# The high part of relu's output from ScalarE's second read of the accumulator, in place of VectorE's cast

## What was changed

ScalarE runs relu a second time from PSUM and writes the high part itself, two more instructions of 128x256 for each of the 64 "up" jobs. VectorE's cast of 128x512 is gone. The bank counts as read only after the second pair, and the subtraction waits for both pairs.

```diff
-        x2h_done = sem("hidden_high_done")
+        x2f_done = sem("hidden_done")
...
                         e = nc.scalar.activation(x2f[:, n % 2, i * 256:(i + 1) * 256], ps[:, i * 256:(i + 1) * 256],
                                                  ACT.Relu, bias=bup[:, h:h + 1])
+                    e.then_inc(x2f_done, 1)
+                    for i in range(2):
+                        h = 2 * (n % 4) + i
+                        e = nc.scalar.activation(x2_hl[0][:, h, :], ps[:, i * 256:(i + 1) * 256],
+                                                 ACT.Relu, bias=bup[:, h:h + 1])
                     e.then_inc(taken["up"], 1)
...
             def hidden_low(c, label, job):
                 n = job[1]
-                dve.wait_ge(x2h_done, count(c, label, "up", n))
+                dve.wait_ge(x2f_done, count(c, label, "up", n))
+                dve.wait_ge(taken["up"], count(c, label, "up", n))
                 parts, src = hidden_parts(n)
                 V.tensor_tensor(parts[1], src, parts[0], ALU.subtract).then_inc(x2l_done, 1)
...
-                elif kind == "up":
-                    dve.wait_ge(taken["up"], count(c, label, kind, n))
-                    parts, src = hidden_parts(n)
-                    V.tensor_copy(parts[0], src).then_inc(x2h_done, 1)
...
                 elif kind == "up":
-                    pool.wait_ge(x2h_done, count(c, label, kind, n))
+                    held(pool, x2f_done, count(c, label, kind, n))
+                    pool.wait_ge(taken["up"], count(c, label, kind, n))
                     parts, src = hidden_parts(n)
                     G.tensor_tensor(parts[1], src, parts[0], ALU.subtract).then_inc(x2l_done, 1)
```

## What the kernel has to compute

```python
w_up = dequant4bit(w_up_q, w_up_scale).T                 # 256 x 1024
y1 = x1 @ w_up + b_up + x1 @ w_up_lora_a @ w_up_lora_b
x2 = jax.nn.relu(y1)                                     # 4096 rows x 1024
w_down = dequant4bit(w_down_q, w_down_scale).T
y2 = x2 @ w_down + b_down + x2 @ w_down_lora_a @ w_down_lora_b
...
x = x + _layernorm(_L0_ffn_ref(_layernorm(x, axis=-1), ...), axis=-1)
```

## The kernel as it stood

| | |
|---|---|
| median of 3 runs | 932.15 us (932.05 to 932.81) |
| profiled execution, its span | 934.0 us |
| TensorE matmul busy | 828.6 us (89%) |
| VectorE busy | 707.9 us (76%), 1493 instructions |
| ScalarE busy | 581.8 us (62%), 1297 instructions |
| GpSimd busy | 505.4 us (54%) |
| chain that ended last | PE 54%, DVE 21%, ACT 14%, issue 8% |

### One profiled run, no edit

One profiled execution on the slowest core, in us unless ns is written; L12 is line 12 of the kernel. 1 busy time (PEld: TensorE's weight loads), 2 busy tenths in 40 slices (PEclk: granted clock), 3 DMA queues, 4 the chain that ended last, 5 costly groups with the idle time before them and its releaser, 6 DMA issues.

```text
span 934.0 us, 19280 instructions
## 1 busy us (share of the span) xinstructions
PE 828.6 (89%) x6298; PEld 720.8 (77%) x6298; DVE 707.9 (76%) x1493; ACT 581.8 (62%) x1297; POOL 505.4 (54%) x555
## 2 busy tenths in 40 slices
PE   4688999899889998899898998899988999979866
PEld 3566787699767977789776997679877898769866
DVE  5777788887788677887688767887778877886644
ACT  3665676766767666676566667676666766765432
POOL 2464336755567554685467555665546845665320
PEclk9989999999999999999999999999999999999869
DMA  6110300000100101000100001001010011000100
GB/s 174 46 49 1 98 24 1 1 25 20 58 1 1 42 2 58 1 12 31 59 1 1 24 20 58 1 1 36 7 58 1 2 40 35 1 1 2 42 4 23
DMA packets 22703, 24.83 MB, mean 27 GB/s; under 512 B 5056, under 2 KB 20048, under 8 KB 22624
## 3 DMA queue, kind: packets, MB, share of 16 engines
q1 hardware_dynamic: 22624, 23.65, 8.3%
HBM read 19.45 MB, written 4.19 MB: 25 GB/s over the span
## 4 chain that ended last, share of the span: by engine, by line
PE 54%; DVE 21%; ACT 14%; issue 8%; POOL 1%; DVEq 1%; DMA 0%; ACTq 0%; POOLq 0%; SPq 0%
PE ring L520 34%; PE ps_s L471 8%; PE ps_t L483 3%; ACT turned L731 3%; DVE nmax L833 3%; ACT scratch L773 3%; ACT prob L705 3%; DVE qrot L957 2%; ACT turned L730 2%; PE ps_s L468 2%; DVE kwin L982 2%; DVE straight L941 2%; DVE st L880 2%; ACT p_h L712 1%; DVE p_l L839 1%
## 5 line engine op out<-in xcount | busy, mean ns | idle before, releaser
L1152 POOL TENSOR_TENSOR turned<-turned,cs 128x512 f32<-128x512 f32 x160 | 207.9, 1303 | 85.2 <-ACT turned L731 85.0
L712 ACT ACTIVATE p_h<-ps_t 128x640 f16<-128x640 f32 x128 | 89.8, 702 | 149.0 <-PE ps_t L487 148.9
L471 PE MATMUL ps_s<-kwin,qrot 128*128 128x160 f32 x1024 | 182.5, 305 | 0.0
L705 ACT ACTIVATE prob<-ps_s,nmax 128x160 f32<-128x160 f32 x512 | 159.4, 396 | 34.8 <-DVE nmax L833 32.2
L941 DVE TENSOR_TENSOR straight<-ring,cs 128x512 f32<-128x512 f32 x160 | 110.1, 688 | 81.8 <-ACT turned L731 80.8
L471 PEld LDWEIGHTS ps_s<-kwin,qrot 128*128 128x128 f32 x1024 | 158.0, 195 | 5.3
L730 ACT ACTIVATE turned<-ring 64x512 f32<-64x512 f32 x160 | 95.0, 594 | 106.0 <-PE ring L520 85.2
L1195 POOL COPY pfront<-prob 128x128 f32<-128x128 f32 x128 | 50.1, 391 | 135.2 <-ACT prob L705 134.9
L839 DVE SCALAR_TENSOR_TENSOR p_l<-ps_t,p_h 128x640 f16<-128x640 f32 x128 | 105.0, 820 | 20.8 <-ACT p_h L712 20.1
L833 DVE TENSOR_REDUCE nmax<-ps_s 128x4 f32<-128x640 f32 x128 | 104.3, 815 | 15.3 <-PE ps_s L471 15.3
L520 PE MATMUL ring<-xt_h,wq_h 128*128 128x512 f32 x256 | 110.7, 433 | 4.8 <-DVE wq_l L919 4.5
(11 more groups left out here) (135 smaller groups left out, 2069.2 us busy)
## 6 DMA issues: line engine op xcount, KB each, us to landing
xa<-in_L_attn_x SPq DMA_DIRECT2D x8, 512.0 KB, 4.2
cs<-in_tables SPq DMA_DIRECT2D x8, 512.0 KB, 3.3
scratch<-in_L_attn_x SPq DMA_DIRECT2D x8, 512.0 KB, 5.0
out<-scratch SPq DMA_DIRECT2D x16, 256.0 KB, 3.1
scratch<-in_L_attn_wq SPq DMA_DIRECT2D x4, 512.0 KB, 6.0
m<-in_mask SPq DMA_DIRECT2D x8, 160.0 KB, 3.2
scratch<-in_L_ffn_w_up_q SPq DMA_DIRECT2D x1, 1024.0 KB, 5.7
scratch<-in_L_ffn_w_down_q SPq DMA_DIRECT2D x1, 1024.0 KB, 5.0
```

Source lines behind the costliest of these rows:

```text
L471: mm = pe.matmul(ps_s[:, bb, pr * KEYS:(pr + 1) * KEYS], qrot[:, g % 2, blk, 2 * pr:2 * pr + 2, :].rearrange("p r q -> p (r q)"), kwin[:, ...
L705: e = nc.scalar.activation(prob[:, k, :], ps_s[:, k // 2, (k % 2) * KEYS:(k % 2 + 1) * KEYS], ACT.Exp, bias=nmax[:, n % 2, k:k + 1])
L712: nc.scalar.activation(p_hl[0][:, m % 2, :], ps_t[:, 0:5 * P], ACT.Copy, scale=PSCALE).then_inc(ph_done, 1)
L1152: G.tensor_tensor(turned[:, n % 2, :], turned[:, n % 2, :], cs[:, 1, :], ALU.mult).then_inc(sin_done, 1)
```

## A guess before measuring

The prediction took TensorE to set the pace, busy 89% of the span with 54% of the chain of waits. It summed 932.15 + 1.5 (epilogue) + 1.4 (chunks) = 935.0 us, range 930.5 to 942 us.

## Measured

Change in run time: +1.2%.

The changed kernel took 944.95 us (median of 4 runs, 942.84 to 947.57), the kernel before 932.48 us beside it (932.05 to 935.96): a ratio of 1.0122, 95% interval 1.0094 to 1.0149. It is slower by 12.5 us, above the forecast of 935.0 us and above the range of 930.5 to 942 us.

The account below looks back on a forecast made before the run.

Parts of the forecast that it names:

- TensorE has other jobs queued between scores and the next transposes, which should absorb nearly all of it.: Chunks: TensorE's queued jobs absorb nearly all of the about 1.1 us by which copies, cosine product and maxima move.
- move by about 1.1 us: Slot 9: 1.6 us more ScalarE work ahead of the copies, against 0.56 us idle, delays copies, cosine product and maxima.
- Slot 10, with few jobs, leaks a little: Chunks: a little of the delay gets through in slot 10; chunks put at 0.2 us each over seven, 1.4 us.
- The rival of the forecast: TensorE does not absorb the 1.1 us in 28 slots: up to 960 us, thought far off; no separate chance given.
- VectorE's saved 0.75 us per slot mostly becomes waiting for ScalarE.: Up slots within chunks: VectorE's 0.75 us saved per slot by dropping casts turns mostly into waiting for ScalarE.
- The epilogue, put at 1.5 us: Epilogue: ScalarE becomes slower engine; last "down" about 1 us later, first half loses about 0.5 us, together 1.5 us.
- The job was taken at 1.6 us: Epilogue: each "up" job with two relu pairs takes ScalarE about 1.6 us, against one arriving every 1.36 us.

## Looking back

### Why the prediction was wrong

**The main cause.** In slot 10 TensorE transposes the probabilities of slot 9. The last of these transposes (that of the front keys) waits for VectorE's sum of the attention parts of slot 7, which VectorE forms in slot 9. In the six chunks between the first and the last this sum stands in VectorE's order behind the cosine product of the rotation, which waits for ScalarE's two copies, which stand behind the relus. Doubling the relus made that sum late: the transpose, which did not wait before, waited up to 1.64 us, and slot 10 grew from 33.3 to 43.6 us over these six chunks, 10.3 of the 12.5 us measured. In the last chunk, where the sum stands ahead of the product, slot 10 did not grow (5.11 us before and after), though the copies came about as late. With nothing but the sum put ahead of the cosine product, the kernel with all second relus took 934.4 us against 934.62 us for the kernel before (ratio 1.0001); with the copies put ahead of the second relus instead, 936.84 us. In the kernel before, the same place of the sum changed nothing (934.53 against 934.63 us).

**The step that failed: "TensorE has other jobs queued between scores and the next transposes, which should absorb nearly all of it."** The forecast followed the delayed copies into the maxima and the exponentials, where TensorE does have room, and left out that VectorE's sum stands behind the same cosine product. That sum had next to no room: before, in the fifth of the six chunks, it ended at 634.90 us (634.54 and 0.36) and the transpose started at 635.15 us, 0.25 us later. The kernel's source shows the wait (the front transpose waits for the sum of two slots before), and the trace of before shows the room; neither was read.

**The size of the delay: the copies and what follows would "move by about 1.1 us".** That was worked out for one slot on its own, but slots 8 and 9 stand side by side and the delay of the first goes into the second. In the fifth middle chunk slot 9's exponentials started 4.11 us ahead of the scores of slot 10 before (629.24 to 633.35) and 2.95 us ahead after (634.19 to 637.14): 1.16 us less, before the relus of slot 9 had run at all. With the second relus only in slots 12 and 13 it was still 4.1 us in all six chunks, so the shift comes from slot 8. The start before:

```profile
629.24 1.25 ACT L705 ACTIVATE prob<-ps_s,nmax 128x160 f32<-128x160 f32 x4
```

From those exponentials to the end of the sum it then took 5.66 us before (629.24 to 634.90) and 6.40 us after (634.19 to 640.59): 0.74 us more. Together 1.90 us, less the room of 0.25 us: 1.65 us. The transpose started another 0.14 us after the sum's end (640.73), so it came 1.79 us later after the scores than before (3.59 against 1.80 us); the trace lists 1.64 us of it as waiting.

The part that comes from slot 8 is not the same in every chunk. In the first middle chunk the granted clock of TensorE fell to the lower of its two levels, 1.2 GHz, in slot 7, which took 7.98 us. TensorE was then late itself, slot 9's exponentials started 3.85 us ahead of the scores of slot 10 instead of 2.95 us, the transpose waited 0.73 us, and slot 10 took 6.56 us instead of 7.3 to 7.5 us.

**"Slot 10, with few jobs, leaks a little", put at 0.2 us a chunk.** The place was right, the size was off by a factor of nine: 10.3 us over six chunks is 1.7 us in each. And what can be measured was all there: with the second relus only in slots 12 and 13 the kernel took 933.38 us, no slower than before (ratio 0.9985), with them only in slots 8 and 9 it took 942.54 us (7.6 us slower, ratio 1.0081) with slot 10 at 43.7 us in sum. The rival of the forecast, up to 960 us if TensorE absorbed nothing in 28 slots, priced every slot alike; what decides is which slot's late result somebody waits for.

**"VectorE's saved 0.75 us per slot mostly becomes waiting for ScalarE."** Right for the changed kernel. VectorE's waits for ScalarE's copies ahead of the cosine product, before and after (us in sum, times):

```profile
  ACT turned L731: 80.8, 94
```

```profile
  ACT turned L731: 141.7, 93
```

VectorE lost 44 us of work and gained 61 us of waiting ahead of this one instruction. The forecast had 27 us less work on VectorE and 51 us more on ScalarE, from the length of a single cast and pair; it was 44 and 45 us. What was not foreseen is that the removal has a value once the second relus are there: with the cast kept behind them the kernel took 954.05 us, 7 to 9 us more than without it.

**The epilogue, put at 1.5 us.** The mechanism was right: ScalarE became the slower engine there and the last low part comes later. It cost 0.9 us in the profiled pair, 0.2 us of it by the fifth of the eight jobs (forecast 0.5 us) and the rest behind it (forecast 1 us); two profiled runs with the same epilogue differ by more, 56.8 and 55.4 us, so its cost is known only roughly. The job was taken at 1.6 us and took 1.43 us, since instructions that follow each other without a gap overlap: four relus start 0.36 us apart on average though each is listed at about 0.5 us. By the Trainium skill, "ScalarE: Activation LUTs", in the section "What ACT_TABLE_LOAD costs", an activation with a bias per partition takes 280 ns and 0.833 ns per element, and one that follows another directly 93 ns less, an estimate of 1.6 us for the four; the trace's 1.43 us decides.

**Where the rest is.** 10.3 and 0.9 us make 11.2 of 12.5 us; the rest is within the interval (8.8 to 13.9 us). Part of it may be the comparison itself: the 932.48 us of the kernel before are the median of four runs, and 19 runs on each of two chips gave 934.6 us, 10.3 us below the changed kernel.

The profiled pair shows only 7.0 us, because the profiled run of before lost time in other places that the changed kernel's did not. Slots 6 to 8 of the last seven chunks were 3.7 us shorter in sum after than before, and the first chunk too (102.5 and 98.8 us); slot 0 of the six middle chunks was 2.1 us longer. In slots 6 and 7 the granted clock explains it. Before, it fell to 1.2 GHz for a stretch in slot 7 in four of the last seven chunks and in slot 6 in the other three; after, in slot 7 once, in slot 6 three times, and in three chunks in neither. The windows of the fifth middle chunk, before and after (busy us of PE, PEld, DVE, ACT, POOL, granted clock, DMA):

```profile
616.40:619.80 3.40, 3.40 (x17) 2.48 (x16) 2.86 (x10) 2.62 (x8) 3.17 (x4) 0.51 0.00 0
```

```profile
621.20:624.60 3.40, 3.40 (x31) 2.90 (x29) 2.96 (x11) 3.36 (x9) 3.17 (x4) 1.00 0.00 0
```

Where the clock fell in slot 7, slots 6 and 7 together took 15.8 to 16.2 us, and 14.6 us both where it fell in slot 6 and where it fell in neither. Slot 8 gives some of that back (in the fifth middle chunk 6.5 instead of 7.0 us), so that a fall in slot 7 cost a middle chunk 1.1 us over the three slots (22.7 against 21.6 us). TensorE's waits ahead of these two windows were alike, 0.92, 0.36 and 0.33 us before and 0.91, 0.38 and 0.33 us after, so they alone do not decide it. What does was not tried.

### What to carry to other kernels

When an engine gets more work ahead of something, list everything that stands behind it in the program order of each engine that waits for it, and look up for each of these who waits and how much earlier than needed it was ready before. A small reduction behind a product can be the one with 0.25 us of room. The same sum held up the same transpose in the kernel before, 29.8 us in total, in slots 3, 6 and 7 mainly; whether another place of the sum gains there was not tried. The Trainium skill says in "Perfetto Trace Analysis", under optimizing scalar and DVE operations, that moving work to ScalarE may make sense if VectorE is saturated. Here VectorE was busy 76% and waited for ScalarE in just these slots, and the runs agree with the condition: in slots 12 and 13, where the move cost nothing, it brought nothing either (933.38 against 934.62 us, the ratio between 0.9963 and 1.0007). If such a move is wanted, put what others wait for ahead of the long wait, and count neighbouring slots together, since a delay in one goes over into the next.

### What the runs showed of the hardware

A second relu out of PSUM is cheap on ScalarE when it follows directly: a pair of 128x256 added 0.71 us (start to start, 635.31 to 636.03) although a pair alone is listed at 0.86 us. VectorE's casts of the same form took 409 to 1436 ns; the reason was not looked for. TensorE's granted clock fell to its lower level once a chunk or not at all in slots 6 and 7 of an otherwise periodic kernel. A fall in slot 7 cost a middle chunk 1.1 us, a fall in slot 6 nothing: slot 6 took 8.9 instead of 7.8 us, and the wait of 0.9 us for VectorE's sum that TensorE otherwise had in slot 7 was gone. So two profiled runs can differ by several us without any difference in the program.
